# Scores' rows in natural order, probabilities loaded in whole transfers, and the next weights split earlier in the step

**Profiler page.** How to read it: one execution, slowest core, us unless ns; L and a number is a source line. 1 busy time by engine, 2 the same in 40 slices (tenths; PEclk the granted TensorE clock), 3 DMA queues, 4 the chain that set the end, 5 groups by cost and what they waited for, 6 DMA issues and landing times. The chain is left out here.

```text
span 1667.8 us, 23354 instructions
## 1 busy us (share of the span) xinstructions
PE 1527.5 (92%) x7296; PEld 1248.1 (75%) x7296; DVE 1000.0 (60%) x2119; ACT 632.0 (38%) x1215; POOL 719.7 (43%) x586
## 2 busy tenths in 40 slices
PE   6899999999999999999998479999799999389998
PEld 6777778777778777787776458888588888266776
DVE  6746776777777767776777335444344444646562
ACT  5722222222222222222222347665466665343332
POOL 6734554545544454544554324333243332323443
PEclk9999999999999999999999799999899999689999
DMA  7722212222122222122214993329933332723311
GB/s 273 248 93 64 63 46 64 81 63 63 55 65 69 63 65 75 43 69 75 64 38 121 255 274 108 101 75 262 279 109 101 101 101 84 246 76 140 114 69 57
DMA packets 87768, 183.82 MB, mean 110 GB/s; under 512 B 12032, under 2 KB 28800, under 8 KB 87552
## 3 DMA queue, kind: packets, MB, share of 16 engines
q1 hardware_dynamic: 81456, 170.47, 34.6%
q10 hardware_dynamic: 6256, 12.65, 2.1%
HBM read 129.60 MB, written 53.48 MB: 110 GB/s over the span
## 5 line engine op out<-in xcount | busy, mean ns | idle before, releaser
L49 PE MATMUL q_ps<-x_hi,w_hi 128*128 128x512 f32 x1024 | 401.1, 392 | 25.9 <-DVE prod L628 20.1
L51 PE MATMUL q_ps<-x_hi,w_lo 128*128 128x512 f32 x1024 | 400.8, 391 | 0.0
L50 PE MATMUL q_ps<-x_lo,w_hi 128*128 128x512 f32 x1024 | 400.1, 391 | 0.0
L898 DVE TENSOR_TENSOR vw_lo<-vw_ps,vw_hi 64x256 fp32r<-64x256 f32 x512 | 216.2, 422 | 274.1 <-ACT vw_hi L845 268.9
L885 POOL TENSOR_TENSOR w_lo<-w_raw,w_hi 128x512 fp32r<-128x512 f32 x128 | 165.1, 1291 | 309.9 <-ACT w_hi L837 309.9
L596 POOL TENSOR_TENSOR q_lo<-rot,q_hi 128x512 fp32r<-128x512 f32 x128 | 165.0, 1295 | 233.3 <-ACT q_hi L562 233.3
L49 PEld LDWEIGHTS q_ps<-x_hi,w_hi 128*128 128x128 f32 x1024 | 192.7, 188 | 73.3 <-DVE prod L628 25.5
L845 ACT CAST vw_hi<-vw_ps 64x256 fp32r<-64x256 f32 x512 | 188.2, 368 | 124.7 <-PE vw_ps L51 113.1
L562 ACT CAST q_hi<-rot 128x512 fp32r<-128x512 f32 x128 | 79.6, 622 | 382.7 <-DVE rot L632 324.6
L50 PEld LDWEIGHTS q_ps<-x_lo,w_hi 128*128 128x128 f32 x1024 | 192.6, 188 | 41.2
L51 PEld LDWEIGHTS q_ps<-x_hi,w_lo 128*128 128x128 f32 x1024 | 192.5, 188 | 40.6
(11 more groups left out here) (132 smaller groups left out, 2502.1 us busy)
## 6 DMA issues: line engine op xcount, KB each, us to landing
w_raw<-in_wo SPq DMA_DIRECT2D x128, 256.0 KB, 2.6
w_raw<-in_wq SPq DMA_DIRECT2D x32, 512.0 KB, 5.2
probs_scratch<-pt_hi SPq DMA_DIRECT2D x64, 256.0 KB, 2.6
probs_scratch<-pt_lo SPq DMA_DIRECT2D x64, 256.0 KB, 3.2
x_hi<-probs_scratch SPq DMA_DIRECT2D x128, 128.0 KB, 6.6
x_lo<-probs_scratch SPq DMA_DIRECT2D x128, 128.0 KB, 6.7
x_in<-in_x SPq DMA_DIRECT2D x16, 512.0 KB, 4.4
attn_scratch<-ahead_y ACTq DMA_DIRECT2D x8, 1024.0 KB, 4.4
```

Source lines behind the costliest of these rows:

```text
L49: pe.matmul(out, hi, rhs_hi, start=first, stop=False, **kw)
L50: pe.matmul(out, hi, rhs_lo, start=False, stop=False, **kw)
L51: return pe.matmul(out, lo, rhs_hi, start=False, stop=last, **kw)
L898: done = nc.vector.tensor_tensor(vw_lo[at], vw_ps[i][b * SK:(b + 1) * SK, h, :], vw_hi[at].bitcast(F32), ALU.subtract)
```

**Timings so far.**

- time, median of 3 runs: 1669.99 us (1665.1 to 1674.5)
- the profiled execution's own time: 1669.62 us
- its span in the trace: 1667.8 us
- mean granted TensorE clock: 0.973
- PE busy: 1527.5 us (92%)
- VectorE, ScalarE, GpSimd busy: 60%, 38%, 43%
- `attend`: about 92 to 930 us
- `project`: about 930 to 1420 us
- PE busy in 930:940, 940:950, 950:960: 3.56, 9.04, 8.44 us
- PE busy in 1170:1180, 1180:1190, 1190:1200: 8.20, 5.10, 5.49 us
- loads of probabilities: 128 of each part, 128 KB each, 6.6 us from issue to landing

**Computes.**

```python
q = (layernorm(x) @ wq)                       # 4 x 512 x 1024 @ 1024 x 4096, 32 heads of 128
k = (ctx @ wk); v = (ctx @ wv)                # 4 x 64 x 1024, 8 heads, each for 4 query heads
q, k = apply_rope(q, pos), apply_rope(k, pos)
scores = einsum('bhqd,bhkd->bhqk', q, k) / sqrt(128)
attn = softmax(scores + mask, axis=-1)
out = einsum('bhqk,bhkd->bhqd', attn, v) @ wo
x = x + tanh(g_xattn) * out
```

**Change tried.** The keys of the two heads of a pair lay interleaved in blocks of 32 rows (32 of head 0, 32 of head 1, again); now the 64 rows of head 0 come first and then those of head 1. The mask is laid out to match. The maximum and the sum over a head's two blocks are then exchanged between neighbouring quarters of 32 partitions, in four operations instead of two. The probabilities in DRAM have the order that `project` wants, so a pair's part is loaded by one transfer over 128 partitions instead of four over 32. And `split_w` for the next pair's part 0 stands ahead of the exponential (ScalarE) and of the low part of the probabilities (GpSimd) in the step.

```diff
--- before.py
+++ after.py
@@ -335,11 +335,8 @@
 def load_probs(sp, scratch, p_hi, p_lo, p_in, pair, hp):
 
     for n, part in enumerate((p_hi, p_lo)):
-        for k in range(2):
-            for h in range(2):
-                of, to = (2 * k + h) * BLK, (2 * h + k) * BLK
-                src = scratch["probs"][n, hp, of:of + BLK, pair * PB * S:(pair + 1) * PB * S]
-                sp.dma_start(part[to:to + BLK, hp].bitcast(F32), src).then_inc(p_in[hp], 16)
+        src = scratch["probs"][n, hp, :, pair * PB * S:(pair + 1) * PB * S]
+        sp.dma_start(part[:, hp].bitcast(F32), src).then_inc(p_in[hp], 16)
 
 
 def attend(nc, a, scratch, x_hi, x_lo, w_raw, w_hi, w_lo, ident, following):
@@ -421,11 +418,11 @@
 
         def own_block(part, h):
 
-            return part[h * HALF:(h + 1) * HALF].rearrange("f c b (k n l) -> f (c b) k n l", k=2, n=2)[:, :, :, h]
+            return part[h * HALF:(h + 1) * HALF, :, :, h * SK:(h + 1) * SK]
 
         def raw_keys(h):
 
-            return key_raw[h * HALF:(h + 1) * HALF].rearrange("f c b (k l) -> f (c b) k l", k=2)
+            return key_raw[h * HALF:(h + 1) * HALF]
 
         def over_key_heads(eng, slot, peel_last):
 
@@ -560,6 +557,8 @@
                         act.wait_ge(rot_ready, 2 * u - 1 + c)
                         wait(act, st_done, u - 1)
                         nc.scalar.copy(q_hi[:, c], rot[:, c]).then_inc(q_hi_ready, 1)
+                if j % B == B - 1 and not (last and j >= B):
+                    split_w(hp + 1, 0)
                 if has(g, j, 2):
                     act.wait_ge(shifted_ready, u - 1)
                     nc.scalar.activation(shifted[:], shifted[:], ACT.Exp).then_inc(exps_ready, 1)
@@ -568,8 +567,6 @@
                     act.wait_ge(pt_ready, u - 2)
                     wait(act, pt_stored[i], 32 * (4 * g + (j - 3) // 2))
                     nc.scalar.copy(pt_hi[:, i], pt[:]).then_inc(pt_hi_ready, 1)
-                if j % B == B - 1 and not (last and j >= B):
-                    split_w(hp + 1, 0)
 
             over_key_heads(act, slot, True)
 
@@ -614,8 +611,8 @@
         def _(dve):
             def both_halves(out, part, moved, op):
 
-                for half in range(2):
-                    here, there = (slice(n * SK, (n + 1) * SK) for n in (half, 1 - half))
+                for quarter in range(P // BLK):
+                    here, there = (slice(n * BLK, (n + 1) * BLK) for n in (quarter, quarter ^ 1))
                     done = nc.vector.tensor_tensor(out[here], part[here], moved[there], op)
                 return done
 
@@ -803,7 +800,7 @@
                 n, i = place(pair, q, hp), hp % NBUF
                 pe.wait_ge(vw_hi_ready, n + 1)
                 pe.wait_ge(vw_lo_ready, n + 1)
-                pe.wait_ge(p_in[hp], 128 * (pair + 1))
+                pe.wait_ge(p_in[hp], 32 * (pair + 1))
                 for bank in range(NACC):
                     d, b = bank // PB, bank % PB
                     if hp == 0:
@@ -1479,7 +1476,7 @@
     return {
         "x": n(x).reshape(T, D),
         "ctx_t": n(ctx_4096).reshape(CTX, D).T,
-        "mask": np.repeat(n(mask_BxSxS2_ff0).transpose(2, 0, 1).reshape(2, 1, BLK, B, S), 2, 1).reshape(P, B, S),
+        "mask": np.tile(n(mask_BxSxS2_ff0).transpose(2, 0, 1), (2, 1, 1)),
         "g_xattn": np.broadcast_to(n(g_xattn), (P, 1)), "g_ffn": np.broadcast_to(n(g_ffn), (P, 1)),
         "wq": n(L0_xattn_wq).reshape(KT, P, HP, 2, 2, HALF).transpose(2, 4, 1, 0, 3, 5).reshape(HP, 2, P, KT, P),
         "wkv": np.concatenate([wk, wv], 0),
```

**After the run.** The edit saved 3.7% of the run time.

| | before | after |
|---|---|---|
| time, median | 1670.58 us | 1608.94 us (1607.85 to 1610.61) |
| ratio, 95% interval | | 0.9634 (0.9605 to 0.9663) |
| span of the profiled execution | 1667.8 us | 1606.1 us |
| start of the first query matmul | 90.6 us | 87.1 us |
| `attend`, first to last query matmul of L49 (the first of the three products) | 814.8 us | 789.2 us |

The attention stage gave 25.6 us, close to the forecast, but the projection gave 31.5 us where 6 had been put down. The first 3.5 us lie in a stage that the change doesn't touch: over the traces of this study that stage took 86.5 to 92.2 us with the same code, so this part is no effect of the change.

A forecast was written before the change was run, and what follows sets the result against it. TensorE was taken to limit the attention stage, and bytes as much as issues the projection's first pass. 1670 - 22 - 3 - 6, with 0.5 back, gave 1639 us, range 1627 to 1652.

The forecast's parts named there:

- the loading of the probabilities: Projection, two loadings: whole loads give 6 us together, from none to 15, as the bytes stay.
- the limit of the issues: Projection's first pass, TensorE 73% busy: issues bind, but bytes as much, at DMA share 1.06 and 283 GB/s.
- The moved split: Attention stage, new head pairs: the earlier split fits into idle time, so nearly all of 22 us of TensorE gaps go.
- VectorE's four more operations: Attention stage: 0.7 us more a step, within about 2.6 us idle; off the path except 0.5 us in the tail.
- The end of the attention stage: Attention stage's end: with 8 whole loads instead of 32 quarter loads, stores are issued in time, about 3 us gained.
- The forecast of a slower end: Attention stage: moved split delays exponential and next step's VectorE work, whole loads gain nothing: 1682 us; chance of slower 0.03.

**Why the prediction was wrong.**

The prediction said 1639 us, 1627 to 1652, and the kernel took 1608.94. The direction was right; the size failed in one term above all, the loading of the probabilities, which has 25.5 us of the 30 between forecast and result.

**The main cause of the difference.** It had been argued that while the probabilities load, the DMA engines are full at a share of 1.06 and 283 GB/s, so that the bytes bind as much as the issues, the bytes stay, and whole loads give 6 us, from none to 15. They gave 31.5: the projection went from 482.3 to 450.8 us, and with the loads alone put back to four of 32 partitions the kernel took 1645.85 us, 36.9 more. The step that failed is taking a full share for the highest rate that these transfers could have. The share is the time that packets take, and these packets were long, not many: the same 4096 B took 240 ns in the mean in the kernel before, where each part came in four transfers over 32 partitions, and 166 with whole loads, so at the same share the engines moved 283 and then 403 GB/s. The clue stood in the trace of before. In its first 90 us, where whole tiles of 128 partitions load, several slices are above 380 GB/s at a share no higher (405, 384, 402 and 412 GB/s at 1.03 to 1.07; view of DMA traffic, 0 to 90 us in 40 slices; the first line is the share in tenths, 9 for 0.9 or more):

```profile
DMA  0899976988069759893998798896999966310333
GB/s 18 270 405 384 402 297 239 288 311 308 22 184 391 249 228 335 273 382 117 412 236 288 257 366 277 322 276 221 303 302 334 331 179 244 111 59 15 109 117 117
```

**What made the packets long is that a transfer writes only some of the 128 partitions.** Two transfers over 64 partitions for each part took 1663.32 us at 238 GB/s; two over all 128 partitions and half the columns, as many and as large, took 1611.32 us at 381. Four transfers over 32 partitions that read rows spread over the whole source took as long as four that read neighbouring rows (1645.72 against 1645.85 us), so the source isn't the cause. The Trainium skill, page SBUF — State Buffer, section "Door 1: The DMA port swizzle", says that partitions 0 to 31 and 0 to 63 both reach only 8 of the 16 DMA ports and all 128 reach all; the page DMA: Bandwidth & Descriptors, section "The descriptor swizzle", adds that in a transfer over 128 partitions each DMA engine writes one port. By that rule loads over 32 or 64 partitions have a ceiling of about 218 GB/s and whole ones of about 436 (the page's figures). The loading stretch also holds loads over all partitions, 256 KB of wo for each 1024 KB of probabilities and at times 128 KB of values, so an estimate from these two figures is 242 to 252 GB/s for the mixture. The runs show 228 to 243 GB/s with halves of 64 partitions, 241 to 283 with quarters of 32 and 396 to 403 with whole loads. So they agree on the size of the step from narrow to whole, but not on 32 and 64 partitions being alike. Which DMA engine wrote which partitions no run here shows. Why quarters are faster than halves stays open: with the whole loads of the kernel after replaced by quarters, the stretch ran at 260 to 275 GB/s the first time and 241 to 251 the second, with halves at 231 to 243 and 228 to 235. Both orders alternate between the partitions below and above 64; it may be that shorter transfers overlap better, but that was not tried.

**The number of transfers is a second ceiling close by.** The issuing queue spends 0.46 to 0.48 us on each. With four transfers of 256 columns over all partitions the packets were short (52 ns for 1024 B) and the DMA share only 0.92 to 0.95, but the queue never paused, at 299 GB/s, and the kernel took 1634.6 us. So in the kernel before, the width bound at about 275 GB/s, with the DMA engines full, and the issues would have bound at about 300; whole loads remove both, and that is why so much came at once. The prediction had seen the limit of the issues; what it had wrong was the other one.

**The moved split.** It was said that GpSimd's split, done after the softmax's part, made TensorE wait at each new pair, 22.5 us in all, though the label named a product of VectorE; and that the split would fit into idle time ahead of the exponential. Right: no gap is left, and every step but the first takes 12.32 us. A step is the 48 query matmuls of one pair and batch; those with a gap mostly took 14.17 us, 1.85 more than the others, for 1.56 us of idle time, as the matmuls just after it ran at a slightly slower pace. Over 15 gaps that makes 26.9 us where 22 had been put down. The stage's first step gave 1.2 us of it back, since the granted clock was at 0.5 for 6.8 us there and not for 3.4, and 25.6 us are left.

**VectorE's four more operations.** That they lie off the path was right for this kernel, and right only because of the split's new place. With the split late again and all else of the change kept, the attention stage took 826.7 us, 11.9 more than before, and the kernel 1645.71: TensorE's gaps grew from mostly 1.56 to mostly 1.9 us (28.3 us in all, not 22.5), which fits a softmax that is longer by two small operations ahead of the exponential, and after three of them the clock fell, at 1.6 us each. Another 1.4 us are the first step, where the clock was low for longer. So the two parts don't add: with the split late the new layout costs some 10 us in this stage, and moving the split in this layout gives 37.5, where the gaps of the old one cost 26.9.

**The end of the attention stage.** About 3 us were expected from stores that no longer queue behind 32 issued loads, with 0.5 us lost to VectorE's longer tail. ScalarE's wait of 6.24 us for a store is gone, and from the last query matmul to the first of the projection it took 29.3 us instead of 31.0 (31.2 with four transfers over 32 partitions put back). It gave 1.7 us.

**The forecast of a slower end.** It had been said that the kernel could take 1682 us if the moved split delayed the exponential; no sum led to that time. ScalarE does the split in 1.05 us and is then idle for 1.35 us before the exponential, so nothing was delayed.

**What to carry to other kernels.**

A DMA share of 1.0 is no proof that bytes bind: compare the GB/s at that share, and the length of a packet of the same size, with another stretch of the same trace, and if they differ by a third or more, as 283 and 403 GB/s do here, look at how many partitions the transfers write. Load in transfers over all 128 partitions, cut by columns where they must be cut, and few enough that the issuing queue (0.47 us each here) isn't the next limit. When work of one engine must be finished for a buffer change, put it where its condition falls, not where the source code is tidy: here the same instructions earlier in the step took 37 us off in the new layout of the scores' rows.

**What was not expected of the hardware.**

- Halves of 64 partitions were slower than quarters of 32 (1663.32 against 1645.85 us), though half as many transfers and twice as large.
- With the split late in the new layout, TensorE was idle 15 times for 1.62 to 1.94 us in a stage where it is otherwise always busy. After three of these gaps, of 1.90, 1.90 and 1.93 us, the granted clock fell from the level of 2.4 GHz to that of 1.2, for 3.4 us from 0.8 to 1.5 us after work began again (granted clock 0.51 in the window of 244 to 247.4 us; matmuls 0.43 us apart instead of 0.23), 1.6 us lost each. After the 15 gaps of 1.16 to 1.56 us in the kernel before, it fell in none.
- With whole loads the DMA engines moved 396 to 403 GB/s from DRAM into the on-chip memory over 30 us (916 to 946 us).
